# First gate product moved to the first fold block's bank and begun with the turned high parts; dummies between the pieces of the first weight chunk taken out

## The edit

Four things are edited. The two dummy matmuls after each round of the first chunk's pieces are gone. The gate product of c = 0 accumulates in bank 0, the bank of the first fold block, and has a function of its own: for each k it does high by high and low by high as soon as high part k has been copied, and the product with low rest k one step later. To free bank 0, ScalarE copies fold block 0 out before it splits the first gate weights, and no longer beside chunk 0's down product. The up product now waits for the low rest of its weights only ahead of the first matmul that reads it, and for their high part ahead of the first of all.

```diff
--- before.py
+++ after.py
@@ -44,7 +44,6 @@
 NEWTON_STEPS = 3
 QUAD, QUADS = 32, 4
 WARM_UP = 8
-KEEP_WARM = 2
 GATE, UP, DOWN, REST = range(4)
 
 
@@ -67,7 +66,7 @@
 put("split_x", range(2 * KD, 3 * KD), (3, GATE), (3, UP))
 put("sum_wk", [0], (0, UP))
 put("centre_wk", [0], (0, DOWN))
-put("store_fold", range(KD), (0, DOWN), (1, GATE))
+put("store_fold", range(1, KD), (0, DOWN), (1, GATE))
 put("guess", [1], (4, UP))
 put("keys", [1], (2, GATE))
 put("keys_split", [1], (2, UP))
@@ -193,6 +192,7 @@
         ps = ctx.enter_context(nc.psum_tensor("ps", [P, 8, N], F32))
 
         B_GATE, B_UP, B_SIDE, B_AX = 4, 5, 6, 4
+        GATE_BANK = [0] + [B_GATE] * (HC - 1)
         TURN_BANKS = (B_GATE, B_SIDE, B_SIDE + 1, B_UP)
 
         wo_first_loaded = [sem(f"wo_first_loaded{i}") for i in range(2)]
@@ -436,12 +436,28 @@
                     if place == step:
                         stage(i)
 
+            def first_gate():
+
+                def part(a, b, k, first=False, last=False):
+                    return mm(ps[:, GATE_BANK[0], :], (gu_hi, gu_lo)[a][0][:, 0, k, :], xt_own[:, b, k, :],
+                              start=first, stop=last)
+
+                pe.wait_ge(fold_copied, 1)
+                pe.wait_ge(gu_lo_ready, 1)
+                for k in range(KD):
+                    pe.wait_ge(xt_hi, k + 1)
+                    part(HI, HI, k, first=(k == 0))
+                    part(LO, HI, k)
+                    if k > 0:
+                        pe.wait_ge(xt_lo, k)
+                        part(HI, LO, k - 1)
+                pe.wait_ge(xt_lo, KD)
+                part(HI, LO, KD - 1, last=True).then_inc(gate_done, 1)
+
             def gate(c):
                 pe.wait_ge(gu_lo_ready, 2 * c + 1)
                 wait(pe, silu_done, c)
                 for k in range(KD):
-                    if c == 0:
-                        pe.wait_ge(xt_lo, k + 1)
                     last = triple(ps[:, B_GATE, :], lambda a: (gu_hi, gu_lo)[a][c % 2][:, 0, k, :],
                                   lambda b: xt_own[:, b, k, :], k == 0, k == KD - 1)
                     if k == KD - 1:
@@ -449,13 +465,15 @@
                     one_beside((c, GATE), k)
 
             def up(c):
-                if c == 0:
-                    pe.wait_ge(xt_lo, KD)
-                pe.wait_ge(gu_lo_ready, 2 * c + 2)
                 wait(pe, mul_done, c)
                 for k in range(KD):
-                    last = triple(ps[:, B_UP, :], lambda a: (gu_hi, gu_lo)[a][c % 2][:, 1, k, :],
-                                  lambda b: xt_own[:, b, k, :], k == 0, k == KD - 1)
+                    for i, (a, b) in enumerate(SPLIT):
+                        if k == 0 and a == LO:
+                            pe.wait_ge(gu_lo_ready, 2 * c + 2)
+                        elif k == 0 and i == 0:
+                            pe.wait_ge(gu_hi_ready, 2 * c + 2)
+                        last = mm(ps[:, B_UP, :], (gu_hi, gu_lo)[a][c % 2][:, 1, k, :], xt_own[:, b, k, :],
+                                  start=(k == 0 and i == 0), stop=(k == KD - 1 and i == 2))
                     if k == KD - 1:
                         last.then_inc(up_done, 1)
                     one_beside((c, UP), k)
@@ -474,18 +492,14 @@
                         one_beside(at, t)
 
 
-            def keep_warm(times):
-                for _ in range(times):
-                    mm(ps[:, B_SIDE, 0:P], ones_square[:], ones_square[:], start=True, stop=True)
-
             pe.wait_ge(const_ready, 1)
-            keep_warm(WARM_UP)
+            for _ in range(WARM_UP):
+                mm(ps[:, B_SIDE, 0:P], ones_square[:], ones_square[:], start=True, stop=True)
             pe.wait_ge(const_ready, 4)
 
             for n in range(2):
                 for i in range(3):
                     fold_first(n, i)
-                keep_warm(KEEP_WARM)
             for j in range(1, KD - 1):
                 for i in range(3):
                     fold_part(j, i)
@@ -494,7 +508,7 @@
             for t in range(TT):
                 turn(t)
             fold_whole_part(KD - 1)
-            gate(0)
+            first_gate()
             up(0)
             for c in range(1, HC):
                 gate(c)
@@ -640,6 +654,7 @@
                 copy(fold_hi[:, j, WO], fold_whole[:, j, WO]).then_inc(wo_hi_ready, 1)
             act.wait_ge(aggr_ready, TT)
             nc.scalar.activation(std[:], mv[:, 0:TT, 1], ACT.Sqrt, bias=eps_col[:, 0:1]).then_inc(std_ready, 1)
+            store_fold(0)
             split_gu(0, GATE)
             split_gu(0, UP)
             for k in range(KD):
@@ -654,7 +669,7 @@
                 beside(stages, (c, GATE))
                 act.wait_ge(gate_done, c + 1)
                 wait(act, mul_done, c - 1)
-                nc.scalar.activation(silu[:, c % 2, :], ps[:, B_GATE, :], ACT.Silu).then_inc(silu_done, 1)
+                nc.scalar.activation(silu[:, c % 2, :], ps[:, GATE_BANK[c], :], ACT.Silu).then_inc(silu_done, 1)
                 if 0 < c < HC - 1:
                     split_gu(c + 1, GATE)
                 beside(stages, (c, UP))
```

## The program it belongs to

```python
xn = layernorm(x)                             # x: (2, 2048, 512), fp32
scores = (sum over 16 equal heads) (xn @ Wq.T) . (xn @ Wk.T)     # rank 64
s = softmax(scores) @ (xn @ Wv.T) @ Wo.T
g = silu( (silu(xn @ w_gate.T) * (xn @ w_up.T)) @ w_down.T )     # hidden 2048
return x + s * g
```

## The kernel as it stood

| what | value |
| --- | --- |
| time, median of 3 runs | 228.92 us (228.61 to 254.91) |
| time of the profiled execution | 228.91 us |
| its span, slowest core | 227.4 us (cores 225.9 to 227.4) |
| TensorE busy | 221.7 us (98%) |
| VectorE, ScalarE busy | 159.5 us (70%), 114.2 us (50%) |
| share of TensorE in the chain that ended last | 95% |
| load of the last chunk's Wo (256 KB) | issued at 5.40 us, lands 10.5 us later |
| load of gate and up weights of c = 0 | ScalarE's first copy from it starts at 18.33 us |
| last low rest that the first keys product needs | ends at 40.65 us (39.96 + 0.69) |
| first keys product on TensorE | starts at 41.84 us |
| granted TensorE clock in each 4 us up to 36 us | 1.00 |

### Its profile

How to read it: one execution, slowest core, us unless ns; L and a number is a source line. 1 busy time by engine, 2 the same in 40 slices (tenths; PEclk the granted TensorE clock), 3 DMA queues, 4 the chain that set the end, 5 groups by cost and what they waited for, 6 DMA issues and landing times.

```text
span 227.4 us, 3433 instructions; the slowest of 8 cores (225.9 to 227.4 us)
## 1 busy us (share of the span) xinstructions
PE 221.7 (98%) x994; PEld 184.0 (81%) x994; DVE 159.5 (70%) x297; ACT 114.2 (50%) x199; POOL 4.3 (2%) x20
## 2 busy tenths in 40 slices
PE   6999999999999999999999999999999999999994
PEld 6985788888888888888888888888888888888884
DVE  0685996997985967678985873989520899962255
ACT  3114986564653656573343389464316999302200
POOL 1000000000006000000000000000000000000000
PEclk9999999999999999999999999999999999999999
DMA  4999989795134040403404404412102900000013
GB/s 132 222 312 315 342 216 355 169 288 195 37 103 111 30 138 1 138 3 140 127 13 140 138 15 125 141 61 80 46 0 88 277 6 1 0 3 0 0 46 138
DMA packets 10193, 26.69 MB, mean 117 GB/s; under 512 B 960, under 2 KB 1984, under 8 KB 9536
## 3 DMA queue, kind: packets, MB, share of 16 engines
q1 hardware_dynamic: 9744, 25.17, 36.3%
q10 hardware_dynamic: 432, 1.31, 1.9%
HBM read 24.38 MB, written 2.10 MB: 116 GB/s over the span
## 4 chain that ended last, share of the span: by engine, by line
PE 95%; DMA 2%; DVE 1%; issue 0%; ACT 0%; DVEq 0%; ACTq 0%
PE ps L347 64%; PE ps L507 19%; PE ps L426 3%; PE ps L380 2%; PE ps L407 2%; PE ps L368 2%; DMA fold_whole<-wvo 2%; PE ps L354 1%; PE ps L387 1%; PE ps L479 1%; DVE xt_own L692 0%; ACT xt_own L554 0%; DVE g L930 0%; DVE x_res L933 0%; DVE fold_hi L870 0%
## 5 line engine op out<-in xcount | busy, mean ns | idle before, releaser
L347 PE MATMUL ps<-xt_own,gu_hi 128*128 128x512 f32 x256 | 79.0, 390 | 0.4 <-DVE xt_own L692 0.4
L347 PEld LDWEIGHTS ps<-xt_own,gu_hi 128*128 128x128 f32 x256 | 47.9, 188 | 11.1 <-issue 1.2
L347 PE MATMUL ps<-xt_own,gu_lo 128*128 128x512 f32 x128 | 49.8, 389 | 0.0
L692 DVE TENSOR_TENSOR gu_lo<-gu_whole,gu_hi 128x512 fp32r<-128x512 f32 x32 | 21.9, 685 | 13.2 <-ACT gu_hi L554 13.2
L347 PEld LDWEIGHTS ps<-xt_own,gu_lo 128*128 128x128 f32 x128 | 24.0, 188 | 5.0
L554 ACT ACTIVATE gu_hi<-gu_whole 128x512 fp32r<-128x512 f32 x32 | 19.1, 625 | 16.7 <-DMA gu_whole<-wgu 16.5
L347 PE MATMUL ps<-down_hi,gated_hi 128*128 128x512 f32 x64 | 24.9, 389 | 0.0
L347 PE MATMUL ps<-down_lo,gated_hi 128*128 128x512 f32 x64 | 24.9, 389 | 0.0
L347 PE MATMUL ps<-down_hi,gated_lo 128*128 128x512 f32 x64 | 24.9, 389 | 0.0
L507 PE MATMUL ps<-p_hi,xn_hi 128*128 128x512 f32 x64 | 24.9, 389 | 0.0
L507 PE MATMUL ps<-p_lo,xn_hi 128*128 128x512 f32 x64 | 24.9, 389 | 0.0
(11 more groups left out here) (119 smaller groups left out, 327.6 us busy)
## 6 DMA issues: line engine op xcount, KB each, us to landing
gu_whole<-wgu SPq DMA_DIRECT2D x16, 512.0 KB, 5.0
down_whole<-wdown SPq DMA_DIRECT2D x16, 256.0 KB, 3.4
xn_whole<-x SPq DMA_DIRECT2D x3, 1024.0 KB, 8.8
xr_whole<-xt SPq DMA_DIRECT2D x2, 1024.0 KB, 16.6
fold_whole<-wvo SPq DMA_DIRECT2D x2, 512.0 KB, 8.1
xn_whole<-x SPq DMA_DIRECT2D x4, 256.0 KB, 9.5
fold_scratch<-fold_out SPq DMA_DIRECT2D x1, 1024.0 KB, 6.8
xr_whole<-xt ACTq DMA_DIRECT2D x1, 1024.0 KB, 7.4
```

The source lines that it names most:

```text
L347: ins = mm(dst, stat(a), mov(b), start=(first and i == 0), stop=(last and i == 2))
L692: return nc.vector.tensor_tensor(dst, whole, first.bitcast(F32), ALU.subtract)
```

## Forecast, written ahead of the run

The prediction took TensorE to bound the kernel (busy 98% of the span). Dummies 0.87 us plus gate product 0.45 us, together about 1.3 to 1.4 us, gave 227.6 us, range 226.8 to 228.6 us.

## Timing with the edit

Run time stayed within half a per cent, down by 0.38%.

The changed kernel takes 227.7 us (median of 7 runs, 227.42 us the lowest) against 228.61 us for the kernel before, timed beside it. The ratio is 0.9962 with a 95% interval of 0.9947 to 0.9977: 0.87 us saved, between 0.5 and 1.2 us. One run of seven of the changed kernel, as one of the kernel before, took over 250 us with some cores at a lower clock; such runs are left out of the ratio.

A forecast was written before the change was run, and what follows sets the result against it.

The forecast's parts named there:

- the dummies' 0.87 us: First chunk's pieces: 0.44 us of dummies plus some 0.43 us from 0.85 us of slow work, saved by removing the dummies.
- a loss at the keys product: Keys product, margin 1.19 us: its rests may come earlier by less than TensorE does, giving back 0.1 to 0.3 us.
- the 0.45 us of idle time: TensorE ahead of the first gate product, waiting for a low rest; starting from the high parts was to remove it.
- the dummies lie on the chain: First chunk's pieces: the dummies' 0.85 us and 0.44 us were taken as chain time, worth 0.87 us together.
- the 0.85 us of slow work: First dummy stretch, refilled with slow matmuls that would later take about half the time; worth some 0.43 us.
- the moment of the quickening: When TensorE leaves its slow rate in the fold; assumed to stay at about 10.6 us without the dummies.
- a small loss: Last fold chunk, starting about 16.5 us: Wo lands at 15.9 us, the rest before 17 us, so little is lost.
- The store of fold block 0: ScalarE's copy of fold block 0 was to fit before its copy at 18.33 us, which waits for a load anyway.
- The other side: Fold chunks: without dummies, the slow rate lasts 3 us more, giving about 229.5 us; no chance of its own given.

## Looking back

### Why the prediction was right in its time and wrong in its sum

The main cause of the gain is the first gate product's start. It used to wait for the low rest of the first turned block; begun from the high parts it follows the fourth fold block without idle time. Taking just that back, with all the rest of the change kept, gave 229.52 us, the time of the kernel before (229.47 us); putting just the dummies back gave 228.54 us, the whole gain. The median core, which no single late core moves, says it more sharply. Its span, as the mean of the runs, was 226.97 us in the kernel before, 226.32 us in the changed kernel with the dummies back (0.65 us less), 226.93 us in the changed kernel with the low rest first, and in the kernel before 227.03 us without the dummies and 226.90 us with twice as many; each is uncertain by 0.08 to 0.15 us.

- **The forecast of 227.6 us was met (227.7 us).** Part of that is luck. It was built on 228.9 us for the kernel before, which in seven runs has a median of 228.61 us: the predicted gain was 1.3 us, the measured one is 0.87 us (0.5 to 1.2 us). Without the dummies' 0.87 us, which the runs do not bear out, the sum would have given 228.5 us. And the 0.1 to 0.3 us that it set aside for a loss at the keys product were named but not taken off: 228.92 - 0.87 - 0.45 is 227.6 us already.
- **The first gate product was sized at the 0.45 us of idle time printed ahead of it; it is worth 0.6 us.** From the start of the fourth fold block to the first gate matmul it was 1.47 us before and is 0.67 us after. The block itself occupies TensorE for 0.86 us (the chain's row of it), so before there were 1.47 - 0.86 = 0.61 us in which nothing streamed. Of the 0.80 us by which the first gate matmul now shows up sooner, 0.19 us are overlap with the block before it: its record lasts 0.42 us until the next one begins, where the next ones take 0.23 us. The rest of the execution confirms the size: from the start of the fourth block to the end, the median core took 205.77 us before and 205.19 us after, 0.58 us less; with the dummies put back it took 205.17 us, and with the low rest first 205.96 us.
- **The step that failed: "the dummies lie on the chain", so that taking them out saves 0.87 us.** Taking them out saves nothing that can be measured. The kernel before without them ran at a ratio of 0.9994 (0.9975 to 1.0014), with twice as many at 1.0014 (0.9991 to 1.0038). The row was read rightly, but from the slowest core of one execution, core 7, whose first load was late and which alone of the eight ran its matmuls at the slow rate until about 10.6 us. Both parts of the term, the 0.85 us of slow work and the moment of the quickening, were things of that core: after the change no core ran at the slow rate later than 7.4 us in the profiled execution. On six of the other seven cores TensorE had caught up with the loads and waited 0.31 to 1.08 us for the last chunk's weights, so a shorter path to that wait only makes the wait longer. The prediction looked for this (it had the last chunk's weights land at 15.9 to 17 us) and took it for a small loss; against a start of the last chunk at 15.4 to 16.7 us on the other cores it is the whole term.
- **Nothing was given back later.** The prediction feared that the first keys product would come to wait for its low rests and cost 0.1 to 0.3 us. After the change the last low rest it needs ends at 39.14 + 0.69 = 39.83 us and the product starts at 41.02 us, 1.19 us later, the same margin as before: ScalarE's copies for it moved ahead too, to 35.84 us from 36.66 us.
- **The store of fold block 0 did not fit where the prediction put it, and it cost nothing.** It was to be over before ScalarE's first copy of gate weights, at 18.33 us; on core 2 after the change it ran from 18.21 us for 0.60 us and that copy began at 18.70 us. ScalarE still idled 1.50 us before the first turned block.
- **Where the rest of the 0.87 us is from stays open.** 0.6 us is inside the interval (0.5 to 1.2 us), so there need not be any; on the median core the first gate product alone was worth 0.65 us.
- **The other side did not win, but something like it exists.** The prediction's rival was that without the dummies the matmuls stay slow for longer, for a time of 229.5 us. In the kernel before without the dummies 9 of 11 runs had a core with a mean granted clock of 0.993 or less, and in 6 of them it was the slowest core; with the dummies 6 of 33 runs had one. In the two such cores that were profiled the clock was at half for about 3 us of the fold. So the zero measured for the dummies may hold a small saving and this cost: leaving such cores out, the slowest of the others had a mean span of 227.73 us without the dummies and 227.93 us with them. A saving of 0.87 us is not in these numbers either way.

### What to carry to other kernels

The page of the profile shows the slowest core, and what made it the slowest can be its own (here a late load and 3 us of slow matmuls): ask for the same stretch on all cores before a term is put on the chain. The wait that had the same length on all eight cores (0.45 us here) was a property of the program and was worth its full size and more (0.6 us); the dummies, which the wait for a load swallowed on six of the eight cores, were worth nothing that could be measured. Where a product needs a high part and a low rest, order its matmuls so that those that need the high part alone come first. Here that went together with a bank that nothing reads any longer; the new bank alone brought nothing (229.52 us against 229.47 us), and the new order in the old bank, which VectorE still reads at that moment, was not tried.

### What the runs showed of the hardware

In some cores TensorE's clock fell during the fold, after a long idle stretch; in others with as long a stretch it did not. After the change core 2 idled 1.88 us up to 9.93 us; stretches of 2 us from 8 us on (busy times by engine, then the granted clock, DMA share, GB/s):

```profile
8.00:10.00 2.00, 0.12 (x2) 0.10 (x1) 0.84 (x2) 0.63 (x1) 0.00 (x0) 1.00 0.94 288
10.00:12.00 2.00, 2.00 (x8) 1.62 (x9) 1.90 (x5) 0.63 (x1) 0.00 (x0) 0.84 0.99 270
12.00:14.00 2.00, 2.00 (x7) 1.51 (x6) 2.00 (x6) 0.00 (x0) 0.00 (x0) 0.50 1.00 292
14.00:16.00 2.00, 2.00 (x9) 1.62 (x8) 1.50 (x5) 0.30 (x1) 0.00 (x0) 0.81 1.08 341
```

The granted clock is 0.50 from 12 to 14 us, the lower of its two levels (1.2 against 2.4 GHz), although TensorE was busy all the time; four matmuls of 512 columns took 13.98 - 12.27 = 1.71 us there, and take 0.91 us at the full clock. Core 7 of the same execution idled 1.89 us up to 9.94 us and kept 1.00. That core then waited 0.85 us for the last weights, while core 2 had no such wait, so the slowdown cost core 2 some 0.6 us at the last chunk (17.09 against 16.49 us). In the kernel before without the dummies two of eight cores, idle 1.97 and 2.39 us, had it; in the kernel with the low rest first four cores idled 1.75 to 2.17 us there and all kept 1.00. With the dummies in place (the kernel before, the changed kernel with them back, and twice as many) no core idled longer than 0.9 us between the first piece and the last fold block, apart from the waits for the last chunk's load of up to 1.16 us, and the mean clock of no core was under 0.997 in those profiles. But the dummies do not rule the fall out: among all runs, a core with a mean clock of 0.993 or less was there in 8 of 56 runs with the dummies and in 14 of 26 without them. When it fell is known only for the profiled ones. The Trainium skill, "TensorE: Matmul & The Clock Gate", Part 1, says that the lower clock is the default, that activity releases it and idleness brings it back, and that the monitor runs on its own time, not tied to the kernel's start; by the last of these the same idle time can have either outcome, and cores 2 and 7 agree with that. That the idle stretch is what brought the clock down on core 2 is the likeliest reading, but no run varied it alone.

The slow rate is seen earlier too, with a granted clock of 1.00 in the record: on core 7 of the kernel before six matmuls of 256 columns took 1.28 us at 9.39 us, on core 2 after the change 0.72 us at 6.45 us. It lasted beyond 8 us on two of 24 cores in the three profiles with the dummies and on five of 24 in the three without them; what sets its end is not shown. Nor was it tried which of the two, the record of the clock or the spacing, tells of the clock there; the spacing is what the time is made of.
